# A running count in the focus, attention copies on ScalarE, the selection's chain on VectorE alone, and new instruction orders

## The chip, the cores and the metric

One core of a Trainium2 chip runs one program that works through a network of eight layers for four sequences. The metric is the device time of one execution in microseconds (us). Engines: PE is TensorE, DVE is VectorE, ACT is ScalarE, POOL is GpSimd, SP is the queue that issues most DMAs.

## The reference, cut to what matters

`x` is (4, 512, 256). Eight layers follow each other, each added to `x`; three of them meet the change.

```python
# layer 0, attention: 16 heads of 16, window 128, 16 global tokens, causal
scores = einsum(Q, K) / 4 + mask; out = softmax(scores) @ V

# layer 1, feed-forward: which 256 of 512 tokens take the heavy path
def step(ab, _):                      # 50 iterations
    a, b = ab
    a = logk - logsumexp(s + b)       # over the 512 tokens
    b = -relu(s + a)
scores = exp(s + a + b)
_, idx = top_k(scores, 256)           # light path for all, heavy path for idx

# layer 4, attention by a feature map: q and k each pass
x = abs(leaky_relu(x)) + 1e-6
x = softmax(log(x) * focusing_factor) * mean(x)      # over 256 channels
keep the 11 largest of each head's 16 values, zero the rest
```

## The kernel before

Each sequence of 512 tokens lies as four tiles of 128 tokens on the partitions. A sequence is a stage `b` of two halves: `first(b)` (layers 0 to 3) and `second(b)` (layers 4 to 7). Both are generators that yield at named pieces; every engine runs the same merged list of pieces. Stage 0 is `first(0)` alone, stages 1 and 2 merge `first(b)` with `second(b-1)` by the string `WEAVE` (f takes the next piece of the first lane, s of the second), and stage 3 merges `first(3)` and then `second(3)` with `second(2)` by `END`. So the order on each queue is written out by hand, and an engine that waits in one lane holds the other lane too.

Pieces of `first`: `k*`, `q*`, `v*` are projections; `u0` to `u39` are the attention of layer 0 in 36 units of two heads (or four heads' global rows, "G"); piece `u` multiplies scores for unit u on PE (L650, L646, L635), adds the mask and takes maxima on DVE (L1952), takes the exponential on ACT (L1569), turns unit u-2 on PE (L665) and copies it from PSUM to `PTs` (L1977, DVE), and multiplies unit u-4 with V (L699). The last softmax must have left the score bank before the next unit's scores are written there: in a merged stage one pair of banks serves all units.

`light`, `c0` to `c47`, `l1`, `e1` and so on, `rank` are the chain of layer 1: 4 rounds of 12 steps. A step needs the sum over 512 tokens of min(ev, level). DVE sums 4 columns per partition (L2033), PE adds the partitions with a 128x128 matrix of 1/k and one moving column (L863), and the next step reads the sum from PSUM. At a round's end ACT takes a logarithm and new exponentials (L1625, L1608). Beside each step PE does one piece of `dense_ffn` (L716, L739: 16 products of 512 columns, 4 and 32 of 256) and DVE one piece of `focus`, the feature map and the top 11 of k. `focus` holds the feature map negated, so that the five largest values of a head are the five smallest in size. It finds each head's 8 largest (64 MAX8 for the 128x1024 values of a sequence, L1885), sets places 5 to 7 of the eight to 1.0, which only the padding of each row to 19 columns holds (L1889), lets 64 MATCH_REPLACE (L1893) put zeros where the five values stand, and copies the result out of its padded rows (L1898): 11 values of 16 remain.

Pieces of `second`: `qf1` to `qf12` are `focus` for q, `t0` to `t16` are the tiles of a mixture of experts (12 products each), `a*` and `b*` are two softmax attentions, `m*` and `y7*` the last feed-forward. `keep_clock` issues bf16 products of 512 columns whose result nobody reads: in stage 0's attention, in stage 0's normalisations, and at the pieces of `ALONE`, the run of `f` at the end of `END`:

```python
ALONE = set(SECOND[-(len(END) - len(END.rstrip("f"))):])
normed_T(b, 7, h_, normed + 6, banks, fillers("xt7", 46))
```

## Time and profile before

| | |
|---|---|
| median of 3 runs | 1725.81 us (1722.31 to 1727.75) |
| the profiled execution | 1724.68 us, of which the span of the core is 1722.9 us |
| busy | PE 1551.7 us (90%), DVE 1101.9 us (64%), ACT 512.8 us (30%), POOL 218.2 us (13%) |
| stage 0 | from 0 to about 262 us |
| stages 1 and 2 | about 410 us each |
| stage 3 with its tail | from about 1079 us to the end |

Rows of PE count a float32 product twice (L863 has 96 rows for 48 products) and a transpose once. A row counts a product's time with its pipeline, so rows of PE overlap, and a PE that is busy is not always at full speed. PEclk is the granted clock as a share of 2.4 GHz: 0.50 is 1.2 GHz.

### The profile page before, as it was taken

What the parts mean: (1) busy time and instruction counts of PE and PEld (TensorE: products, weight loads), DVE (VectorE), ACT (ScalarE), POOL (GpSimd) and SP (SyncE); (2) the same over time, 40 slices, a digit from 0 to 9 for tenths busy, and PEclk for the clock granted to TensorE, in tenths of its full rate; (3) what the DMA queues carried; (4) which work ended last, traced back from release to release, by engine and by line L of the source; (5) the groups of instructions that cost most, each with busy time, mean ns of one, the idle gap of its engine ahead of it and who ended that gap; (6) DMA issues with size and microseconds to landing.
All of it is one profiled execution on the core that took longest, in us unless ns stands there. A gap on an engine that the chain in (4) does not pass through costs nothing.

```text
span 1722.9 us, 25327 instructions
## 1 busy us (share of the span) xinstructions
PE 1551.7 (90%) x8382; PEld 1041.7 (60%) x8382; DVE 1101.9 (64%) x4708; ACT 512.8 (30%) x1126; POOL 218.2 (13%) x339
## 2 busy tenths in 40 slices
PE   7998998889999799798999879888998978898898
PEld 3565555557866556456867546445667756685554
DVE  3655767775567875776466776677667676435552
ACT  2326113223352221323353221323342222222220
POOL 2001002020120211002020110200111020203010
PEclk9999999688999899788999999857899998899999
DMA  9000111035521103005641101100054430662100
GB/s 366 2 21 30 56 52 50 1 103 161 183 85 40 61 16 104 26 1 182 201 132 37 68 28 65 65 1 1 25 183 138 129 107 19 196 205 89 37 31 13
DMA packets 42464, 142.54 MB, mean 83 GB/s; under 512 B 4832, under 2 KB 20192, under 8 KB 39904
## 3 DMA queue, kind: packets, MB, share of 16 engines
q1 hardware_dynamic: 39264, 132.53, 22.8%
q0 software_dynamic: 3072, 8.39, 1.4%
q8 instruction: 69, 1.13, 0.3%
q14 instruction: 59, 0.48, 0.1%
HBM read 123.74 MB, written 17.17 MB: 82 GB/s over the span
## 4 chain that ended last, share of the span: by engine, by line
PE 73%; DVE 16%; ACT 4%; issue 3%; DMA 3%; POOL 2%; SPq 0%; DVEq 0%; POOLq 0%; ACTq 0%
PE ps L562 41%; PE ps L716 4%; PE ps L650 3%; PE ps L739 3%; PE ps L568 2%; PE ps L665 2%; PE ps L863 2%; PE ps L699 2%; DVE two L1893 2%; ACT one L1569 2%; PE ps L577 2%; PE ps L646 1%; PE ps L935 1%; DVE ps L1952 1%; DVE small L1784 1%
## 5 line engine op out<-in xcount | busy, mean ns | idle before, releaser
L562 PE MATMUL ps<-xnT,ring 128*128 128x512 f32 x544 | 252.0, 612 | 3.3 <-DVE two L1834 1.2
L1569 ACT ACTIVATE one<-ps,small 128x288 f32<-128x288 f32 (+2 forms) x256 | 104.9, 459 | 244.4 <-DVE small L1952 244.3
L562 PEld LDWEIGHTS ps<-xnT,ring 128*128 128x128 f32 x544 | 104.0, 195 | 121.6 <-issue 114.4
L562 PE MATMUL ps<-ring,two 128*128 128x256 f32 x516 | 130.4, 398 | 10.5 <-DVE two L2350 8.0
L1952 DVE CUSTOM_DVE_ANT_0 ps<-ps,constb 128x288 f32<-128x288 f32 (+2 forms) x256 | 99.5, 430 | 49.5 <-PE ps L650 36.5
L562 PE MATMUL ps<-two,ring 128*128 128x128 f32 (+1 forms) x768 | 113.3, 302 | 6.7 <-DVE two L2284 6.4
L1367 POOL TENSOR_SCALAR small<-small 128x4 f32<-128x4 f32 x44 | 12.9, 293 | 833.8 <-DVE small L1787 833.8
L562 PEld LDWEIGHTS ps<-ring,two 128*128 128x128 f32 x516 | 98.2, 199 | 30.6 <-DVE two L2350 9.7
L863 PEld LDWEIGHTS ps<-small,onesk 128*128 128x128 f32 x384 | 64.8, 191 | 76.8 <-DVE small L2033 53.4
L1977 DVE COPY one<-ps 128x512 f32<-128x512 f32 (+1 forms) x144 | 85.6, 595 | 39.5 <-PE ps L665 34.3
L650 PE MATMUL ps<-one 32*128 32x288 f32 (+1 forms) x384 | 76.0, 476 | 37.1 <-ACT one L1569 25.6
L562 PEld LDWEIGHTS ps<-two,ring 128*128 128x128 f32 x768 | 96.2, 197 | 17.9 <-issue 16.6
L665 PE MATMUL ps<-const,one 128*128 128x128 f32 x448 | 90.9, 328 | 0.5 <-ACT one L1569 0.5
L739 PE MATMUL ps<-ring,one 128*128 128x256 f32 x256 | 81.4, 411 | 0.0
L1827 DVE TENSOR_TENSOR x<-x,ps 128x512 f32<-128x512 f32 x56 | 38.3, 684 | 62.7 <-PE ps L562 62.5
L1502 ACT ACTIVATE two<-ps 128x256 f32<-128x256 f32 (+1 forms) x126 | 54.9, 444 | 77.3 <-PE ps L562 38.3
L650 PEld LDWEIGHTS ps<-one 32*128 32x128 f32 x384 | 36.0, 223 | 65.4 <-ACT one L1569 30.4
L863 PE MATMUL ps<-small,onesk 128*128 128x1 f32 x384 | 62.8, 233 | 14.1 <-DVE small L2033 13.4
L665 PEld LDWEIGHTS ps<-const,one 128*128 128x128 f32 x448 | 56.7, 162 | 29.6 <-issue 26.5
L562 PE MATMUL ps<-ring,one 128*128 128x256 f32 x300 | 71.4, 388 | 1.6 <-DVE one L1837 1.0
L2033 DVE TENSOR_SCALAR_CACHE_REDUCE small<-small,ps 128x4 f32<-128x4 f32 x176 | 38.6, 219 | 51.4 <-PE ps L863 49.7
L716 PE MATMUL ps<-one,ring 128*128 128x512 f32 x128 | 70.8, 652 | 0.0
(354 smaller groups left out, 2958.0 us busy)
## 6 DMA issues: line engine op xcount, KB each, us to landing
ring<-in_experts SPq DMA_DIRECT2D x60, 768.0 KB, 4.5
ring<-in_first SPq DMA_DIRECT2D x16, 1024.0 KB, 4.7
ring<-in_first SPq DMA_DIRECT2D x12, 768.0 KB, 4.3
ring<-in_wint SPq DMA_DIRECT2D x12, 768.0 KB, 4.2
ring<-in_second SPq DMA_DIRECT2D x8, 768.0 KB, 4.6
two<-slots_in SPq DMA_DIRECT2D x9, 640.0 KB, 6.0
slots_out<-two SPq DMA_DIRECT2D x45, 128.0 KB, 4.4
ring<-in_second SPq DMA_DIRECT2D x8, 512.0 KB, 3.8
```

Of the source, the lines that this page charges most:

```text
L562: ins = T.matmul(out_, lhs(k), rhs(k), start=start and k == ks[0], stop=stop and k == ks[-1])
L650: full(T.matmul(o[:, 0:WIN[qt]], q, Kf[r, g, WSTART[qt]:WSTART[qt] + WIN[qt]], start=True, stop=True), keys[j])
L665: ins = T.transpose(o[:, tok(j * len(blocks) + c)], probs[:, slot_of(u), j, start:start + P], ident)
L716: ins = T.matmul(o, heavy(m)[0][:, k, :], xhT[:, k, :], start=(k == 0), stop=(k == 1))
L739: ins = T.matmul(ot, hH[:, m, tok(t)], heavy(m)[1], start=False, stop=(m == 7))
L863: ins = T.matmul(chain[:, n:n + 1], onesk[:, :], rs[:, n % 2:n % 2 + 1], start=True, stop=True)
L1502: taken(A(dst, o if src is None else src(o), ACT.Copy), key)
L1569: taken(A(probs[:, slot_of(u), j, 0:WIN[qt]], psb((b, "S", u, j))[:, 0:WIN[qt]], ACT.Exp, bias=nm[:, u % 2, j:j + 1], scale=-1.0), (b, "S" ...
L1827: taken(V.tensor_tensor(xs, xs, got(dve, key), ALU.add), key)
L1952: V.tensor_tensor_reduce(out=o, in0=o, in1=KB("mask0")[:, WOFF[qt]:WOFF[qt] + WIN[qt]], scale=-1.0, scalar=BIG, op0=ALU.add, op1=ALU.min, ...
L1977: taken(V.tensor_copy(PTs[:, (u - 2) % 4, 0:w], o[:, 0:w]), (b, "PT", u - 2))
L2033: V.tensor_scalar(jc, ev, level, 0.0, ALU.min, ALU.add, accum_out=rs[:, n % 2:n % 2 + 1]).then_inc(rowsum_ready, 1)
```

## The change

Four edits. (1) The chain keeps the whole row of 512 exponentials on every partition (`krow`), and each step is one DVE instruction of 512 columns with an accumulator; the products with the ones matrix, their semaphores and the bank leave PE. ACT's exponentials of a round are of 512 columns. (2) `focus` drops the 64 MATCH_REPLACE8, the padding and the copy; it takes the fifth largest value of each head as a limit, and in whole-tile instructions subtracts it (POOL), counts ties with a running sum inside each head (a scan on DVE), compares (DVE) and multiplies (POOL). (3) The copies to `PTs` go from DVE to ACT. (4) `WEAVE` and `END` are new strings; with `END` ending in two f in place of nine, `ALONE` no longer holds `xt7`.

```diff
-                        ins = T.matmul(chain[:, n:n + 1], onesk[:, :], rs[:, n % 2:n % 2 + 1], start=True, stop=True)
...
+                yield "c25"
+                over_limit(0, b)
+                yield "c31"
+                sparse(0, b)
...
+            def over_limit(i, n):
...
+                g.tensor_tensor(f.above, f.z, f.top8[:, :, 4:5].broadcast_to([P, NT * NH, DK]), ALU.subtract).then_inc(over_ready[i], 1)
...
+            def sparse(i, n):
...
+                g.tensor_tensor(f.ym, f.above, f.z, ALU.mult).then_inc(sparse_ready[i], 1)
...
+                    if 2 <= u < NU + 2:
+                        w = 2 * P if UNITS[u - 2][0] in ("G", 0) else S
+                        copy((b, "PT", u - 2), PTs[:, (u - 2) % 4, 0:w], lambda o: o[:, 0:w])
...
-                        A(ev, ce, ACT.Exp).then_inc(ev_ready, 1)
+                        A(krow, krow, ACT.Exp).then_inc(ev_ready, 1)
...
-                for t in range(NT):
-                    for h in range(NH):
-                        ins = V.match_replace(yout[i][:, t, h, :], top8[i][:, t, h, :], yin[i][:, t, h, :], 0.0)
...
+                link(V.tensor_tensor(f.same, f.top8[:, :, 0:5], limit.broadcast_to([P, NT * NH, 5]), ALU.is_equal))
+                link(V.reduce_sum(f.drop, f.same, AX_X))
+                yield
+                dve.wait_ge(over_ready[i], n + 1)
+                link(V.tensor_scalar(f.count, f.above, 0.0, GRAIN, ALU.is_equal, ALU.mult))
+                link(V.scalar_tensor_tensor(f.count[:, :, 0], f.drop, -GRAIN, f.count[:, :, 0], ALU.mult, ALU.add))
+                link(V.tensor_tensor_scan(f.counts, within[:, :], f.counts, 0.0, ALU.mult, ALU.add))
+                V.tensor_tensor(f.above, f.count, f.above, ALU.is_gt).then_inc(kept_marked[i], 1)
...
-                    V.tensor_scalar(jc, ev, level, 0.0, ALU.min, ALU.add,
-                                    accum_out=rs[:, n % 2:n % 2 + 1]).then_inc(rowsum_ready, 1)
...
+                    ins = V.scalar_tensor_tensor(xlT[:, 0, :], krow, level[:, (n + 1) % 2:(n + 1) % 2 + 1] if n % ITERS else EXP_SHIFT,
+                                                 inv_k.broadcast_to([P, S]), ALU.min, ALU.mult,
+                                                 accum_out=level[:, n % 2:n % 2 + 1])
...
-                    if r not in (2, 3):
+                    if r not in (2, 3, 27, 28, 29):
```

The first place is DVE in stage 0's chain, where its third round begins (`small` holds the four columns, `one` the row, L2023 and L2020 open a round). Before:

```order
260 L2023 SCALAR_TENSOR_TENSOR small<-small 128x1
261 L2020 TENSOR_SCALAR small<-small 128x4
262 L2033 TENSOR_SCALAR small<-small 128x4
263 L2033 TENSOR_SCALAR small<-small,ps 128x4
264 L1885 MAX one<-one 128x8 x4
265 L1889 MEMSET one 128x64x3
266 L2033 TENSOR_SCALAR small<-small,ps 128x4
267 L1893 MATCH_REPLACE one<-one 128x19 x4
```

The same place in the changed kernel (L2043 is the step, L1910 to L1917 the new tail of `focus`; L1916 is the scan):

```order
223 L2036 SCALAR_TENSOR_TENSOR small<-small 128x1
224 L2033 TENSOR_SCALAR one<-one,small 128x512
225 L2043 SCALAR_TENSOR_TENSOR one,small<-one,small 128x512 x2
226 L1904 MAX one<-one 128x8 x4
227 L2043 SCALAR_TENSOR_TENSOR one,small<-one,small 128x512
228 L1910 TENSOR_TENSOR one<-one 128x320
229 L1911 TENSOR_REDUCE one<-one 128x64
230 L2043 SCALAR_TENSOR_TENSOR one,small<-one,small 128x512
231 L1914 TENSOR_SCALAR one<-one 128x1024
232 L1915 SCALAR_TENSOR_TENSOR one<-one 128x64
233 L1916 SCALAR_TENSOR_TENSOR one<-within,one 128x1024
234 L1917 TENSOR_TENSOR one<-one 128x1024
```

Each step grows from 4 to 512 columns and no longer reads PSUM, and the replacements, in groups of four between the steps, become six instructions.

The second place is PE in stage 1's chain. Before, one product with the ones matrix (L863) stands ahead of each piece of the dense path (L716):

```order
512 L716 MATMUL ps<-one,ring 128x512
513 L863 MATMUL ps<-small,onesk 128x1
514 L716 MATMUL ps<-one,ring 128x512
515 L863 MATMUL ps<-small,onesk 128x1
516 L716 MATMUL ps<-one,ring 128x512
517 L863 MATMUL ps<-small,onesk 128x1
518 L716 MATMUL ps<-one,ring 128x512
```

In the changed kernel the same pieces (now L726) stand between whole tiles of the mixture (L1053 turns a tile, L572 with 128 and 256 columns multiplies it):

```order
396 L726 MATMUL ps<-one,ring 128x512
397 L1053 MATMUL ps<-const,two 128x128 x2
398 L572 MATMUL ps<-two,ring 128x128 x8
399 L572 MATMUL ps<-ring,two 128x256 x2
400 L726 MATMUL ps<-one,ring 128x512
401 L1053 MATMUL ps<-const,two 128x128 x2
402 L572 MATMUL ps<-two,ring 128x128 x8
403 L572 MATMUL ps<-ring,two 128x256 x2
```

Tiles `t4` to `t16`, which stood in stage 1's attention and the pieces behind it (`t0` stood before `u29`), now stand in the chain, and the units `u12` to `u21` stand with nothing of the second lane but `qt` between them.

The third place is PE at the very end (`two` holds stage 2's last feed-forward, L568 are 46 products of `keep_clock`). Before:

```order
1522 L562 MATMUL ps<-xnT,ring 128x512 x4
1523 L562 MATMUL ps<-ring,two 128x256 x24
1524 L568 MATMUL ps<-constb 128x512 x46
1525 L577 MATMUL ps<-const,xn 128x128 x8
1526 L562 MATMUL ps<-xnT,ring 128x512 x24
1527 L562 MATMUL ps<-ring,one 128x256 x24
```

And in the changed kernel:

```order
1220 L572 MATMUL ps<-xnT,ring 128x512 x4
1221 L587 MATMUL ps<-const,xn 128x128 x8
1222 L572 MATMUL ps<-ring,two 128x256 x12
1223 L572 MATMUL ps<-xnT,ring 128x512 x24
1224 L572 MATMUL ps<-ring,two 128x256 x12
1225 L572 MATMUL ps<-ring,one 128x256 x24
```

The 46 products are gone, and stage 2's last 24 products (`y70`, `y71`) moved from ahead of the last transposes to behind them. On DVE the gated piece `m5` moved from ahead of `n6c` to behind `n7`.

## Rows read from the trace of the kernel before

**Rows 1.** The chain that ended last, by engine and by line

```profile
PE 73%; DVE 16%; ACT 4%; issue 3%; DMA 3%; POOL 2%; SPq 0%; DVEq 0%; POOLq 0%; ACTq 0%
...
by line: PE ps L562 41.0%; PE ps L716 3.6%; issue 2.9%; PE ps L650 2.9%; PE ps L739 2.9%; PE ps L568 2.4%; PE ps L665 2.4%; PE ps L863 2.1%; PE ps L699 1.7%; DVE two L1893 1.6%; ACT one L1569 1.6%; PE ps L577 1.5%; PE ps L646 1.3%; PE ps L9
```

**Rows 2.** Stretches: length, PE PEld DVE ACT POOL busy, PEclk, DMA

```profile
146.50:199.30 52.80, 49.57 (x206) 31.37 (x207) 33.59 (x307) 20.68 (x34) 0.00 (x0) 0.94 0.04 16
290.00:320.00 30.00, 21.16 (x182) 11.74 (x183) 26.12 (x240) 6.49 (x16) 0.67 (x1) 0.56 0.10 36
320.00:428.00 108.00, 99.81 (x702) 70.76 (x701) 69.51 (x244) 35.16 (x89) 13.08 (x26) 0.82 0.31 101
477.00:577.00 100.00, 94.47 (x412) 63.73 (x410) 67.65 (x394) 33.82 (x63) 12.21 (x14) 1.00 0.15 50
...
1157.80:1173.50 15.70, 14.59 (x89) 7.92 (x88) 9.40 (x31) 4.46 (x10) 0.71 (x3) 0.50 0.00 1
...
1256.00:1317.00 61.00, 59.64 (x315) 43.33 (x316) 38.34 (x319) 26.24 (x49) 7.04 (x7) 1.00 0.52 174
```

**Rows 3.** Timeline of stage 0's chain: one step's DVE instruction

```profile
197.50 0.22 DVE L2033 TENSOR_SCALAR_CACHE_REDUCE small<-small,ps 128x4 f32<-128x4 f32 x1 [0.56 <-PE ps L863]
```

**Rows 4.** PE groups from 477 to 577 us: busy, mean ns, idle before

```profile
L863 PE MATMUL ps<-small,onesk 128*128 128x1 f32 x96 | 15.1, 226 | 3.5 <-DVE small L2033 3.3
```

**Rows 5.** The stretch of one tile of the mixture in stage 1

```profile
451.81:454.72 2.91, 2.91 (x24) 2.80 (x23) 2.01 (x6) 1.88 (x6) 1.57 (x6) 1.00 0.24 99
```

**Rows 6.** Timeline of stage 0's ranking on DVE: 512 columns with accumulator

```profile
204.06 0.74 DVE L2075 SCALAR_TENSOR_TENSOR one<-one,small,constb 128x512 f32<-128x512 f32 x1
204.73 0.08 DVE L2075 DVE_READ_ACCUMULATOR one<-one,small,constb 128x1 f32 x1
```

**Rows 7.** DVE groups of the whole run, shapes kept apart

```profile
L1977 DVE COPY one<-ps 128x512 f32<-128x512 f32 x96 | 65.6, 684 | 33.5 <-PE ps L665 33.2
...
L2153 DVE TENSOR_TENSOR x<-x,one 128x1024 f32<-128x1024 f32 x4 | 4.9, 1224 | 0.1
...
L1868 DVE TENSOR_SCALAR one<-one,cols 128x1024 f32<-128x1024 f32 x5 | 3.8, 753 | 2.5 <-ACT one L1521 2.3
```

**Rows 8.** DVE groups of stage 3's chain, 1256 to 1317 us

```profile
L1893 DVE MATCH_REPLACE8 one<-one 128x19 f32<-128x19 f32 x64 | 9.7, 164 | 0.0
...
L2283 DVE SCALAR_TENSOR_TENSOR two<-two,ps 128x256 f32<-128x256 f32 x5 | 2.1, 421 | 7.5 <-ACT two L1688 7.5
```

**Rows 9.** Timeline of ACT at 472 us: an exponential of 512 columns

```profile
471.98 0.71 ACT L1599 ACTIVATE one<-one,small 128x512 f32<-128x512 f32 x1
```

**Rows 10.** Timeline of POOL and of DVE at 580 us

```profile
580.79 2.43 POOL L1485 TENSOR_TENSOR two<-two,rows 128x1024 f32<-128x1024 f32 x1
```

```profile
580.95 2.83 DVE L2075 SCALAR_TENSOR_TENSOR one<-one,small,constb 128x512 f32<-128x512 f32 x1
```

**Rows 11.** Timeline of two attention units with no second lane between

```profile
383.61 0.75 PE L650 MATMUL ps<-one 32*128 32x288 f32 x4 [0.96 <-ACT one L1569]
...
384.98 0.89 ACT L1569 ACTIVATE one<-ps,small 128x288 f32<-128x288 f32 x2 [1.35 <-DVE small L1952]
...
385.98 0.69 DVE L1977 COPY one<-ps 128x512 f32<-128x512 f32 x1 [0.68 <-PE ps L665]
...
386.02 0.51 PE L650 MATMUL ps<-one 32*128 32x288 f32 x2
```

**Rows 12.** Timeline of DVE in the last focus, alone on the chip

```profile
1409.08 0.17 DVE L1874 TENSOR_TENSOR small<-small 128x4 f32<-128x4 f32 x1
1409.28 1.31 DVE L1878 TENSOR_SCALAR one<-one,small 128x256 f32<-128x256 f32 x4
1410.62 4.99 DVE L1885 MAX8 one<-one 128x8 f32<-128x16 f32 x64
```

**Rows 13.** Timeline of PE, then of DVE, ahead of the last transposes

```profile
1675.41 10.09 PE L568 MATMUL ps<-constb 128*128 128x512 bf16 x46
```

```profile
1674.45 1.38 DVE L1795 TENSOR_SCALAR xn<-x,small 128x256 f32<-128x256 f32 x4 [1.05 <-POOL small L1368]
```

More of the change, by code:

```diff
@@ L293, in network @@
         lfin = sm(1)
-        ce = sm(NT)
-        ev = sm(NT)
-        jc = sm(NT)
-        rs = sm(2)
+        level = sm(2)
+        inv_k = sm(1)
         rk1 = sm(NT)
@@ L359, in network, with focus_space, heads @@
         PT1 = v3(ar.take(NT * 256), NT)
-        def focus_space(ar):
-            yin = ar.take(NT * NH * 19).rearrange("p (t h n) -> p t h n", t=NT, h=NH)
-            yout_ = ar.take(NT * NH * 19)
-            yout = yout_.rearrange("p (t h n) -> p t h n", t=NT, h=NH)
+        def focus_space(f, ar):
+            f.above = heads(ar.take(NT * D))
+            fa_ = ar.take(NT * D)
             fb_ = ar.take(NT * D)
-            top8 = fb_[:, 0:NT * NH * 8].rearrange("p (t h n) -> p t h n", t=NT, h=NH)
-            return yin, yout, v3(yout_[:, 0:NT * D], NT), v3(fb_, NT), top8
-        yin, yout, fa, fb, top8 = [None, None], [None, None], [None, None], [None, None], [None, None]
+            limit_ = ar.take(NT * NH * 6)
+            f.fa, f.fb, f.z = v3(fa_, NT), v3(fb_, NT), heads(fa_)
+            f.top8 = heads(fb_[:, 0:NT * NH * 8])
+            f.counts, f.count, f.ym = fb_, heads(fb_), heads(fb_)
+            f.same, f.drop = heads(limit_[:, 0:NT * NH * 5]), limit_[:, NT * NH * 5:]
+        def heads(ap):
+            return ap.rearrange("p (h n) -> p h n", h=NT * NH)
+        class Focus:
+            pass
+        focuses = (Focus(), Focus())
         ar = Area(one, ONE)
@@ L385, in network @@
         ar = Area(two_, TWO)
-        yin[1], yout[1], fa[1], fb[1], top8[1] = focus_space(ar)
+        focus_space(focuses[1], ar)
+        fa, fb = [f.fa for f in focuses], [f.fb for f in focuses]
         ym = fb
@@ L1455, in second @@
                 rstd_of(h_, normed, 1e-5)
-                yield "xt4"
-                got(pool, (b, "xT4", 0))
-                g.memset(yin[h_][:, :, :, 16:19], 1.0).then_inc(q_ones_ready, 1)
-                pool.wait_ge(q_ones_ready, b + 1)
+                focus = before(b, 1, 1)
+                yield "qf8"
+                over_limit(h_, focus)
+                yield "qf11"
+                sparse(h_, focus)
                 yield "n5"
@@ L1863, in larger_of, with focus @@
                 link(V.tensor_scalar(fsum[i], fsum[i], -1.0 / D, -1e-6, ALU.mult, ALU.add))
-            def focus(i, n, ones_set, ones):
+            def focus(i, n):
+                f = focuses[i]
+                limit = f.top8[:, :, 4:5]
                 dve.wait_ge(log_ready[i], n + 1)
@@ L2189, in second @@
                 larger_of(b, "q4", h_, before(b, 1, 1))
-                work = focus(h_, before(b, 1, 1), q_ones_ready, b + 1)
+                work = focus(h_, before(b, 1, 1))
                 for f in range(1, 13):
                     yield f"qf{f}"
-                    for _ in range(1 if f < 3 else 5 if f == 3 else 4 if f < 12 else 1):
+                    for _ in range({3: 5, 4: 4, 5: 4, 6: 4, 7: 4, 9: 0, 11: 0, 12: 0}.get(f, 1)):
                         next(work)
```

123 lines of the change are left out of this document (53 added, 70 removed).

## Prediction

> **What bounds the kernel now.** I read the chain that ended last first. PE holds most of it; the lines of dense products lead, the chain's product with the ones matrix (L863) has 2.1%, and the replacements of the last focus 1.6% [rows 1]. Then the stretches, since "PE 90% busy" is an average over unlike stages [rows 2]. The reader is to see four kinds:
> - the selection's chain, PE 49.57 of 52.80 us in stage 0, 94.47 of 100 in stage 1, 59.64 of 61 in stage 3, granted clock 0.94 to 1.00: PE-bound, DVE busy two thirds of it;
> - 290 to 320 us, attention beside the feature map of q: DVE 26.12 of 30, PE 21.16, granted clock 0.56: DVE-bound;
> - 320 to 428 us, attention beside other pieces: PE 99.81 of 108, granted 0.82;
> - 1157.8 to 1173.5 us, attention alone: PE 14.59 of 15.7 busy but granted 0.50. It is not held by products: it waits in a loop, and the low clock (1.2 GHz) stretches what it has.
>
> The single waits come third. A step of the chain on DVE is 0.22 us of work behind 0.56 us of waiting for L863, a pitch of 0.78 [rows 3]. L863 has 15.1 us of rows and 3.5 us of idle time ahead of them in stage 1's chain [rows 4].
>
> **(1) The chain's sum on DVE.** Removed: 48 products a stage (96 rows). Added: 48 DVE instructions of 512 columns with an accumulator. The nearest row, the same operation in the same shape, takes 0.74 us and its accumulator is read by +0.75 [rows 6]; the next linked instruction starts 0.03 later (1409.08 + 0.17, then 1409.28) [rows 12]. A step is 0.80 us, 48 are 38.4. A broadcast column as third operand is not in the trace; its bounds are 0.74 and, if the element rate were that of a two-input 1024-column operation at 1.224 [rows 7], 0.61, so I stay at 0.80. Each of the 3 inner rounds and the first costs: subtraction on 512 columns (half of 0.753 [rows 7], 0.4), hand-over, ACT's exponential of 512 at 0.71 [rows 9], the logarithm and two small steps: about 2.7, where DVE waits; three of them 8.1.
>
> *Stage 0.* Nothing of a second lane lies there. DVE's new sum: steps 38.4, rounds 8.1, scaling 0.8, row sums 1.2, small 0.4, products 1.3 [rows 12], MAX 4.99 [rows 12], the six new instructions 4.2 (part 2), last residual 1.4, and POOL's hold 4.2 (part 2): 65 against 52.80. **+12**, bounds +8 (no hold) to +18 (the scan at its dear bound, the rounds at 4 each). PE's work there, 49.57 − 15.1 = 34 us once the products are gone, at full clock and twice that at half, would become the bound only at half clock; it is then level with DVE.
>
> *Stages 1 and 2.* PE's time falls by the chain products: at most 15.1 + 3.5 = 18.6; at least a quarter of 2.1% of 1722.9, 9. I take 15, near the rows, since PE is full there. The check that DVE does not take over: a tile of the mixture is 2.91 us of PE [rows 5] and about 13 of them move into the chain, so PE there is 100 − 15 + 13 × 2.91 + 5 (g9, taken as less than two tiles) = 128; DVE is 67.65 less 10.6 (48 × 0.22), less the replacements, 9.7 by [rows 8] and a copy, plus 38.4, plus the new instructions 4.2, plus 0.84 a tile (two of 0.421 [rows 8]) = 11, plus hold 4.2, plus 2 for the rounds: 107. PE stays the bound by 21 us; a pitch of 0.80 + 21/48 = 1.24 would close it. **−15 each.**
>
> *Stage 3.* Here 61 us of PE against 38.34 of DVE. Tiles t6 to t8 and y80, y81 join, 5 × 2.9 = 15 of PE, so the same content was 61 + 15 = 76. DVE now: 38.34 − 10.6 − 10.4 + 38.4 + 4.2 + 4 + 4.2 + the rounds' 8.1 = 76. **0.**
>
> **(2) The focus.** Removed: 64 replacements, 9.7 us [rows 8], and a copy of 1024 columns (0.7). Added on DVE: a compare and a sum of 320 columns 0.9 (by the element from 1.224 [rows 7], rounded up), is-equal 0.75 [rows 7], ties 0.1, the scan, and a 1024-column compare 1.2 [rows 7]. The scan is not in the trace: one pass of a two-input operation is 1.22 us, two are 2.45; I take 1.2 in the sum with 2.45 as the end. Sum 4.2, net about 6 us less DVE work for each of 8 focuses. Where it hides: in the chain (PE covers it, or it is already in the sums above). Where it counts: the DVE-bound zone 290 to 320 of stages 1 and 2, and its like in stage 3.
>
> POOL's two new passes hold DVE. The row: at 580.95 an operation of DVE on 512 columns, 0.74 elsewhere, took 2.83 while POOL's 1024-column operation of 2.43 ran [rows 10]. In the new chain krow and the column are both in SBUF, so each of over_limit and sparse holds one step by about 2.1: 4.2 a chain. The Trainium skill, "SBUF — State Buffer", section "Who interferes with whom", says that such a two-SBUF-input operation and GpSimd reading SBUF exclude each other on a shared port pair; the trace agrees (2.83 against 0.74), and were there no such lock, stage 0 would come out 4 lower. The Trainium skill's "DVE: opcode table, instruction layouts, handler registers and perf-mode slots", section "6. Datapath and trigger behaviour", has the scan at half throughput: an estimate from it is 2.1 us, 0.9 dearer than mine in stage 0; no row of this case shows a scan.
>
> **(3) PT copies on ACT.** DVE loses 96 copies of 0.684 (65.6 us) [rows 7] and shorter ones, 0.42. In bare attention the loop is scores, maxima, exponential, scores: 386.02 − 383.61 = 2.41 us a unit [rows 11]; DVE's copy there started after 0.68 of idling, so it is not in the loop, and ACT has 0.89 in 2.41 and takes 0.6 more after its exponential. Worth nothing there; in stage 0 PE and its fillers cover it. It counts in the DVE-bound zone: ten copies, 4.2, with 6 of the focus is 10 of DVE's 26.12; the loop and the half clock take back half. **−5 each in stages 1 and 2**; in stage 3 the zone and the last attention pieces **−8**.
>
> **(4) The orders.** Tiles t4 to t16 leave attention for the chain. Units u12 to u21 stand bare, and PE there is less busy: the clock falls as at 1157.8. A unit costs 2.41 at full clock and, by 15.7 us for five, 3.1 at half [rows 2, 11]. I charge six units 0.65 each: **+4 each.** At the end 46 fillers, 10.09 us of PE, go from ahead of the last transposes, though the normalised rows were finished at 1675.8 (1674.45 + 1.38) [rows 13]; but y70 and y71, 10.6 of PE that had run earlier, now follow them and an idle PE may be at the low clock (2 to 4). **−1.** The last focus, alone with the kernel's tail behind it, is 5 shorter and two POOL passes (2.4 each) stand in its chain, in part beside u9 and joined: **−2.**
>
> Sum: +12 − 32 (two of −15 −5 +4) − 8 + 0 − 2 − 1 = −31 on the profiled 1724.7, which is 1.1 below the median of 1725.8. **1695.**
>
> **The rivals.**
> - *Better.* DVE no longer starves PE in attention, so that the granted clock rises there too. For: 320 to 428 is granted 0.82, and 290 to 320 0.56 only because DVE holds PE. Against: u12 to u21 lose the tiles that kept PE full. If half of what the clock costs in these 108 us (0.18 × 108 / 2 = 10) and 3 of the zone come back in two stages: another −25, 1670.
> - *Nothing.* Lanes couple: each queue waits in its order, the chain product leaves PE but PE then waits for DVE's step or ACT's copy. For: steps are linked, 0.80 against a PE piece of about 1.2. The 32 of stages 1 and 2 go, 1722 to 1726.
> - *Slower, the clock.* With t4 to t16 out of attention, 24 units in each of stages 1 and 2 stand at 1.2 GHz, 18 more than charged: 18 × 0.65 × 2 = +23; the zone's two 5s are stretched away, +10; stage 0 +5: 1733. For: the stretch at 1157.8 looks just so. Against: units u22 to u35 keep other pieces. It decides from about 24 such units a stage.
> - *Slower, DVE.* The step takes 1.1 or more (hold, broadcast operand, linked latency): at 1.3 that is 48 × 0.5 = 24 more in stage 0 and in stage 3, and DVE's 107 becomes 131 over PE's 128 in stages 1 and 2: 1695 + 54 = 1749. It decides from 1.1, where two times 14 eat the gain. Against: the 0.74 of [rows 6].
>
> **How the numbers follow.** Main case 0.51, its own range 1684 to 1706; better 0.18; nothing 0.10; the clock 0.13; DVE 0.08. Terms: stage 0 alone spans 10 us, L863's price 2 × 9.6, the attention zones 10: 1668 to 1732 leaves out some 2 in 10 (half of "DVE", ends of "better" and "clock"). What a measurement of this kernel can tell from no change is about 0.3%, 5 us. Faster: main, better and a little of nothing, 0.70; within: 0.10; slower: 0.20.
>
> **What would show each step.** Stage 0's chain, from light to rank, 60 to 70 us, with the step at 0.80 and no PE in its waits; two steps a chain of 2.5 to 3 beside POOL. In stages 1 and 2 the chain with its tiles at 125 to 131 us, PE busy over 95% at 1.00. Attention from 290: DVE below 60%, a unit at 2.4 to 3.1, the granted clock at 0.6 to 0.8. The last transposes within 2 us of the normalised rows. The prediction is wrong if a step's row is over 1.0, if bare units are not at the loop's pitch, if ACT (now with the copies) holds the exponentials back, or if PE in the chain waits for DVE.

## The result, and the profile after

The changed kernel takes 1735.47 us (median of 6 runs, 1729.64 to 1743.02) where the kernel before took 1726.66 (median of 6): ratio 1.0082, 95% interval 1.005 to 1.0115. It is slower by 9 us; 31 us faster was forecast. The profiled executions stand 11.0 us apart (1735.69 and 1724.68).

The chain that ended last, by engine, then by line, answers to [rows 1]: PE's share fell from 73% to 64%, DVE's rose, and the new step (L2043) leads its lines with 3.2%.

```profile
PE 64%; DVE 20%; ACT 6%; issue 4%; POOL 3%; DMA 3%; SPq 0%; DVEq 0%; POOLq 0%; ACTq 0%
...
by line: PE ps L572 38.9%; issue 4.2%; PE ps L660 3.6%; DVE one L2043 3.2%; PE ps L675 2.6%; ACT one L1592 2.2%; PE ps L726 2.0%; PE ps L709 1.9%; PE ps L587 1.8%; DVE small L1802 1.7%; PE ps L656 1.6%; DVE ps L1971 1.4%; PE ps L936 1.3%; P
```

The stretches of the changed kernel (columns as in [rows 2]): stage 0's chain, the q zone and the rest of attention of stage 1, stage 1's chain, in it the place where the gathered tiles are joined, and stage 3's chain.

```profile
146.20:207.80 61.60, 47.74 (x177) 30.67 (x177) 55.81 (x181) 21.76 (x34) 8.52 (x6) 0.89 0.11 39
300.30:330.00 29.70, 21.16 (x200) 11.97 (x202) 17.84 (x116) 11.51 (x35) 2.73 (x2) 0.68 0.10 36
330.00:442.00 112.00, 98.76 (x714) 68.97 (x711) 68.73 (x250) 51.00 (x116) 21.17 (x36) 0.90 0.19 67
446.50:577.40 130.90, 119.48 (x576) 88.43 (x576) 93.75 (x274) 47.39 (x97) 15.77 (x14) 0.96 0.39 124
...
500.00:525.00 25.00, 16.82 (x67) 13.05 (x66) 16.62 (x57) 5.68 (x8) 11.26 (x11) 0.81 0.26 87
...
1268.00:1342.90 74.90, 59.66 (x303) 48.03 (x303) 62.95 (x198) 30.62 (x58) 14.02 (x11) 0.91 0.50 167
```

DVE's busy time in the q zone fell from 26 to 18 us of 30. Its length fell by little: from the first masked maximum to that of unit `u12` it is 31.0 us before and 28.5 changed in stage 1, 30.9 and 29.4 in stage 2. The chain of stage 1 is full on neither engine, PE 119.48 and DVE 93.75 of 130.9, where PE alone had been full.

DVE's groups in stage 0's chain: the step, the scan, and the comparison of 320 columns beside POOL's pass.

```profile
L2043 DVE SCALAR_TENSOR_TENSOR one<-one,small 128x512 f32<-128x512 f32 x48 | 37.6, 782 | 6.5 <-ACT one L1630 5.6
...
L1916 DVE TENSOR_TENSOR_SCAN one<-within,one 128x1024 f32<-128x1024 bf16 x1 | 2.3, 2290 | 0.0
L1910 DVE TENSOR_TENSOR one<-one 128x320 f32<-128x320 f32 x1 | 2.2, 2170 | 0.0
```

The mean of 782 ns holds one step beside POOL's second pass. In the timeline that step is 2.70 us and its neighbour 0.75:

```profile
187.18 2.70 DVE L2043 SCALAR_TENSOR_TENSOR one<-one,small 128x512 f32<-128x512 f32 x1
...
189.93 0.75 DVE L2043 SCALAR_TENSOR_TENSOR one<-one,small 128x512 f32<-128x512 f32 x1
```

Stage by stage, each trace gives four stretches: attention from the first to the last masked maximum, the pieces from there to the chain's first step, the chain from its first to its last step on DVE, and the rest up to the next stage's attention (in stage 3 to the end). The differences of these marks, in us:

| | before | changed | all three edits, old orders | old edits, new orders |
|---|---|---|---|---|
| stage 0: chain | 52.0 | 62.1 | 62.1 | 52.0 |
| stage 1: attention + pieces behind it | 182.6 | 141.1 | 175.6 | 155.7 |
| stage 1: chain | 98.8 | 131.5 | 108.2 | 144.9 |
| stage 1: behind the chain | 129.1 | 134.8 | 130.1 | 135.4 |
| stage 2: attention + pieces | 178.1 | 146.4 | 178.8 | 153.1 |
| stage 2: chain | 99.1 | 131.7 | 108.0 | 143.9 |
| stage 2: behind the chain | 129.5 | 136.7 | 130.7 | 136.8 |
| stage 3: attention + pieces | 144.6 | 140.4 | 145.1 | 149.2 |
| stage 3: chain | 60.0 | 72.9 | 72.0 | 71.3 |
| stage 3: behind the chain | 406.9 | 393.7 | 398.6 | 400.1 |

The last two columns are the first experiment. Attention of stages 1 and 2 differs by up to 7 us between traces of like kernels (101.8 to 109.0 in new orders with the copies on ACT), so such a difference alone says nothing.

### The profile page after: what moved, and what is told of

Its sections match the earlier page's. It is cut to its first block, busy times and chain, and to the rows that moved or that the text cites. A ratio compares the mean times of both kernels' runs of the same rounds, so it can differ in the third digit from the quotient of the medians.

```text
span 1733.8 us, 23430 instructions
## 1 busy us (share of the span) xinstructions
PE 1497.0 (86%) x7937; PEld 1006.5 (58%) x7952; DVE 1099.7 (63%) x3572; ACT 583.2 (34%) x1270; POOL 255.8 (15%) x349
## 4 chain that ended last, share of the span: by engine, by line
PE 64%; DVE 20%; ACT 6%; issue 4%; POOL 3%; DMA 3%; SPq 0%; DVEq 0%; POOLq 0%; ACTq 0%
PE ps L572 39%; PE ps L660 4%; DVE one L2043 3%; PE ps L675 3%; ACT one L1592 2%; PE ps L726 2%; PE ps L709 2%; PE ps L587 2%; DVE small L1802 2%; PE ps L656 2%; DVE ps L1971 1%; PE ps L936 1%; PE ps L749 1%; PE ps L578 1%; PE ps L603 1%
## 5 line engine op out<-in xcount | busy, mean ns | idle before, releaser
L572 PE MATMUL ps<-xnT,ring 128*128 128x512 f32 x544 | 252.4, 614 | 13.3 <-DVE two L1852 10.6
L1971 DVE CUSTOM_DVE_ANT_0 ps<-ps,constb 128x288 f32<-128x288 f32 (+2 forms) x256 | 99.5, 430 | 152.2 <-PE ps L660 108.2
L572 PEld LDWEIGHTS ps<-xnT,ring 128*128 128x128 f32 x544 | 104.8, 197 | 133.1 <-issue 117.9
L2043 DVE SCALAR_TENSOR_TENSOR one<-one,small 128x512 f32<-128x512 f32 x192 | 151.5, 789 | 12.5 <-ACT one L1630 9.6
L1522 ACT ACTIVATE one<-ps 128x512 f32<-128x512 f32 (+2 forms) x226 | 103.0, 476 | 107.3 <-PE ps L603 26.4
L572 PE MATMUL ps<-ring,two 128*128 128x256 f32 x516 | 129.3, 396 | 8.7 <-DVE two L2365 7.4
L572 PE MATMUL ps<-two,ring 128*128 128x128 f32 (+1 forms) x768 | 114.0, 303 | 15.9 <-DVE two L2299 13.9
L572 PEld LDWEIGHTS ps<-ring,two 128*128 128x128 f32 x516 | 99.2, 200 | 27.9 <-DVE two L2365 9.0
L572 PEld LDWEIGHTS ps<-two,ring 128*128 128x128 f32 x768 | 96.0, 198 | 29.8 <-issue 27.7
L587 PE MATMUL ps<-const,xn 128*128 128x128 f32 x224 | 37.7, 322 | 47.4 <-DVE xn L1813 47.4
L675 PEld LDWEIGHTS ps<-const,one 128*128 128x128 f32 x448 | 57.8, 166 | 33.2 <-issue 30.9
L572 PE MATMUL ps<-ring,one 128*128 128x256 f32 x300 | 69.6, 382 | 1.4 <-ACT one L1522 0.8
L726 PE MATMUL ps<-one,ring 128*128 128x512 f32 x128 | 62.2, 612 | 8.3 <-ACT one L1637 8.3
L749 PE MATMUL ps<-ring,one 128*128 128x256 f32 x256 | 66.9, 399 | 0.0
L587 PEld LDWEIGHTS ps<-const,xn 128*128 128x128 f32 x224 | 30.3, 164 | 59.3 <-issue 39.5
```

Of the source, the lines that this page charges most:

```text
L572: ins = T.matmul(out_, lhs(k), rhs(k), start=start and k == ks[0], stop=stop and k == ks[-1])
L587: ins = T.transpose(o[h][:, tok(t)], xn[half][:, t, h * P:(h + 1) * P], ident)
L675: ins = T.transpose(o[:, tok(j * len(blocks) + c)], probs[:, slot_of(u), j, start:start + P], ident)
L726: ins = T.matmul(o, heavy(m)[0][:, k, :], xhT[:, k, :], start=(k == 0), stop=(k == 1))
L749: ins = T.matmul(ot, hH[:, m, tok(t)], heavy(m)[1], start=False, stop=(m == 7))
L1522: taken(A(dst, o if src is None else src(o), ACT.Copy), key)
```

## Experiments

**Edits and orders apart.** Both are one kernel with the other's two strings, `WEAVE` and `END`:

```diff
-WEAVE = ("ffffsffsffffsffsfffssffffffsfffssfffsfsfssfsssffffsffffffsfsfsfffsffsfsffssssfffffsfffsfffssfffffsfs"
...
+WEAVE = ("fffffsfffsffsffsffssffffsfsffssffsfsfsffsfssfsffsfsffsffsfsfsfssssfssfsfsfffffssfsfsfsfsfsfsfsfsffsf"
...
```

> The changed kernel with WEAVE and END of the kernel before (so that xt7 has its fillers again). Theory A, the edits themselves don't pay, since the chain becomes bound by VectorE where PE has no tiles of the mixture to work on: stage 0's chain +10, stage 3's chain from 60 to about 72, the chains of stages 1 and 2 level at about 100 (PE 85, VectorE 101), attention zones -5 each, so about 1731 us, no more than 0.5% above before. Theory B, the edits pay and the new orders lose it again: about 1700 us.

> The kernel before with WEAVE and END of the changed kernel, no other edit. Theory A (the orders move work but are about neutral): the chain of stages 1 and 2 grows by 13 tiles of 2.91 us to 138 us or more and attention shrinks by as much less 4 us each, the end gains up to 10 us by the missing fillers: 1725 to 1735 us. Theory B (the orders lose what the edits gain): 1750 us or more.

Measured: 1751.21 us, ratio 1.0147 (1.0114 to 1.0181), and 1788.59 us, 1.0391 (1.0352 to 1.0429). The first is 20 us above theory A: the chains of stages 0 and 3 came as it said (62.1 and 72.0), those of stages 1 and 2 took 108 and not 100, and stage 2's attention gave nothing back. The second is theory B's, by far. By the ratios, in us of 1726: with the old orders the edits cost 25, with the new ones they give 53 (1.0391 to 1.0082); the new orders cost 67 on the old edits and give 11 on the new. Neither part has a price of its own: it differs by 78 us with what it stands on. (The new orders are without the 46 fillers at the end, so what those are worth is counted with the orders.) In the old orders stage 1's chain with the edits is PE 85.6 and DVE 89.5 busy of 108.2 us:

```profile
481.00:589.20 108.20, 85.59 (x315) 56.45 (x313) 89.52 (x267) 34.59 (x62) 19.40 (x17) 0.93 0.18 59
```

PE has lost its products and runs short; the moved tiles fill that room (some 41 us of PE work in for 23 us of time). The old edits in the new orders have no such room and pay 45 to 46.

**The copies alone.** Three lines of ScalarE's stream in place of four of VectorE's:

```diff
+                    if 2 <= u < NU + 2:
+                        w = 2 * P if UNITS[u - 2][0] in ("G", 0) else S
+                        copy((b, "PT", u - 2), PTs[:, (u - 2) % 4, 0:w], lambda o: o[:, 0:w])
```

> The kernel before with the copies to PTs on ScalarE, nothing else. My prediction's term: 4.2 us of VectorE in each of three VectorE-bound zones, so -6 to -12 us, 1715 to 1720. Rival: the copy on ScalarE stands ahead of the next unit's exponential in ScalarE's queue and lengthens the loop scores, maxima, exponential: no gain or up to +10 us.

Measured: 1717.47 us, 0.9949 (0.9927 to 0.9971): 6 to 9 us gained, the term's size. ScalarE does not hold the exponentials back.

**The copies back on VectorE in the changed kernel**, the reverse edit:

> The changed kernel with the copies to PTs back on VectorE. With the old orders the copies on ScalarE were worth 6 us alone and 15 us beside chain and focus. Theory (new orders lay attention bare, where the copy on VectorE stands ahead of the next maxima): 20 to 35 us slower than the changed kernel, 1755 to 1770. Rival: 6 to 15 us, 1741 to 1750.

Measured: 1762.19 us, 1.0231 (1.0193 to 1.0268), 26 us slower than the changed kernel by the ratios, within its theory's range, but not for its reason. The theory was that the copy delays the maxima in bare attention. The bare units, though, keep their pitch there: in both kernels the scores from `u12` on run at half clock (1.22 us for four rows) and a few units later are back at full clock. PE of the changed kernel, scores of two units (L656):

```profile
346.81 0.70 PE L656 MATMUL ps<-one 32*128 32x256 f32 x4 [0.40 <-ACT one L1592]
...
349.04 0.70 PE L656 MATMUL ps<-one 32*128 32x256 f32 x4 [0.94 <-ACT one L1592]
```

A unit is 2.23 us at 0.70 for the four rows, which is full clock; with the copies on VectorE the pitch is 2.23 again (350.77 to 353.00).

The marks say where the time went. Of the 30 us between the two traces some 10 lie in the four attentions, and 5.6 in each of stages 1 and 2 lie behind the last masked maximum. There the new orders put `s5`, the arithmetic that assigns tokens to tiles, between `u36` and `u37`, and on DVE the last copy stands behind its small instructions (414.8 to 419.6). PE waits 3.52 us for that copy and then goes on at half clock (0.57 granted from 420.4 to 428.0); with the copy on ACT it waits 0.84 and stays at full clock. Copies on VectorE, DVE's last two copies and PE:

```profile
414.16 0.69 DVE L1993 COPY one<-ps 128x512 f32<-128x512 f32 x1
...
419.64 0.69 DVE L1993 COPY one<-ps 128x512 f32<-128x512 f32 x1
```

```profile
420.44 0.77 PE L704 MATMUL ps<-one 128*128 128x128 f32 x2 [3.52 <-DVE one L1993]
```

And the same products in the changed kernel:

```profile
410.70 0.46 PE L704 MATMUL ps<-one 128*128 128x128 f32 x2 [0.84 <-ACT one L1522]
```

In the old orders, where `s5` stands between `u21` and `u22`, the same stretch is 52.2 us with the copies on either engine (the next experiment has that kernel). So this is one case of the coupling above: the new place of `s5` made the copies on DVE dearer by some 11 us in stages 1 and 2. The rest was not followed.

The same scores with the old edits in the new orders (L646):

```profile
346.08 1.22 PE L646 MATMUL ps<-one 32*128 32x256 f32 x4 [0.51 <-ACT one L1569]
...
349.29 1.22 PE L646 MATMUL ps<-one 32*128 32x256 f32 x4
```

3.21 us, each group of four at 1.22: 1.2 GHz. So with all the old edits the half clock lasts longer: those units are still in it when the changed kernel has left it. That is more than the copies do, since with the copies alone put back the same units are at full clock.

**Chain alone, focus alone, and both** (old orders, copies on VectorE):

```diff
-                    V.tensor_scalar(jc, ev, level, 0.0, ALU.min, ALU.add,
-                                    accum_out=rs[:, n % 2:n % 2 + 1]).then_inc(rowsum_ready, 1)
+                    ins = V.scalar_tensor_tensor(xlT[:, 0, :], krow, level[:, (n + 1) % 2:(n + 1) % 2 + 1] if n % ITERS else EXP_SHIFT,
+                                                 inv_k.broadcast_to([P, S]), ALU.min, ALU.mult,
+                                                 accum_out=level[:, n % 2:n % 2 + 1])
```

> The kernel before with the chain on VectorE and the focus by a running count, copies still on VectorE, old orders. If the copies on ScalarE are neutral, the same as all_edits_old_orders within 3 us; if they help, it is 6 to 12 us slower than that; if they cost, faster.

> The kernel before with the selection's chain on VectorE alone, focus, copies and orders as before. Theory: VectorE bounds every chain, since in the old orders it has 48 x 0.80 us of steps beside 10.6 us fewer replacements than PE has products; with the 64 replacements (10 us) still in it, stage 0's chain +16 to +20, stages 1 and 2 +12 to +18 each, stage 3 +18 to +22: 1785 to 1800 us. Rival (the focus carries half of the 43 us): 1740 to 1750 us.

> The kernel before with the focus by a running count, all else as before. Theory: in the chains PE is the bound and VectorE's saving is hidden; the attention zones and the last focus gain: -4 to -12 us, 1712 to 1720. Rival: POOL's two passes hold VectorE or come late, so that the focus costs: +5 us or more.

Measured: both 1766.24 us, 1.0228 (1.0198 to 1.0259), 15 us above the same with the copies on ScalarE, so that these help here more than alone; chain alone 1750.68, 1.0148 (1.0117 to 1.0179); focus alone 1747.80, 1.0144 (1.0105 to 1.0184). The chain alone lengthened every chain, as its theory said, but by half of what it said or less (stage 0's chain 62.5 us, stages 1 and 2 103.7, stage 3 70.4), and its time is at the rival's 1750 and not at 1785. The focus alone was a miss for the theory: I expected 4 to 12 us gained, and it lost about 23, as the rival had it. The chains grew by 33 us in sum (58.3, 107.5, 107.1, 70.3), where I had held a shorter DVE for hidden, and the rest gave some 12 back. Stage 0's chain from 176 us, the kernel before, then focus alone:

```profile
176.00:198.50 22.50, 20.99 (x102) 14.05 (x102) 17.77 (x186) 4.18 (x5) 0.00 (x0) 1.00 0.01 2
```

```profile
176.00:205.00 29.00, 23.57 (x97) 17.64 (x95) 13.54 (x54) 2.94 (x4) 4.32 (x2) 0.76 0.00 1
```

DVE works less, and the stretch is longer, at a lower clock. DVE's timeline of that kernel shows what stands between steps:

```profile
176.21 2.12 DVE L1925 TENSOR_TENSOR one<-one 128x320 f32<-128x320 f32 x1
178.36 0.49 DVE L1926 TENSOR_REDUCE one<-one 128x64 f32<-128x320 f32 x1
...
179.15 0.70 DVE L1929 TENSOR_SCALAR one<-one 128x1024 f32<-128x1024 f32 x1
179.88 0.27 DVE L1930 SCALAR_TENSOR_TENSOR one<-one 128x64 f32<-128x64 f32 x1
180.18 2.29 DVE L1931 TENSOR_TENSOR_SCAN one<-within,one 128x1024 f32<-128x1024 bf16 x1
182.51 1.23 DVE L1932 TENSOR_TENSOR one<-one 128x1024 f32<-128x1024 f32 x1
```

**Is it the lump, or POOL?** First every long instruction in a piece of its own; then the same without POOL's passes, which go to DVE.

```diff
                 link(V.tensor_scalar(f.count, f.above, 0.0, GRAIN, ALU.is_equal, ALU.mult))
+                yield
                 link(V.scalar_tensor_tensor(f.count[:, :, 0], f.drop, -GRAIN, f.count[:, :, 0], ALU.mult, ALU.add))
+                yield
                 link(V.tensor_tensor_scan(f.counts, within[:, :], f.counts, 0.0, ALU.mult, ALU.add))
+                yield
```

> The focus by a running count alone (old orders), but its four last instructions (is-equal, ties, scan, is-greater: 4.5 us in one piece) each in a piece of its own, a step of the chain between any two. Theory, the lump: PE's product of the chain waits 4.8 us for the step behind the lump, PE idles, and the granted clock then falls to half for the rest of the chain (0.76 from 176 to 205 us): at least half of the 21 us come back, 1725 to 1737 us. Rival, it is POOL's hold and wait, not the lump: 1744 to 1750 us.

> The same with the copies to PTs on ScalarE. If the two edits add up, 6 us below focus_spread; rival, the copies gain more where VectorE has the new focus (15 us were measured with chain and focus): 10 to 15 us below it.

> focus_spread (old orders, focus by a running count alone, one instruction a piece) with POOL's two passes on VectorE, each in a piece of its own. Theory, the hold starts it: in focus_spread the 320-column comparison took 2.11 us beside POOL's pass, PE's chain product waited 1.90 us, and the granted clock was then 0.50 for 17 us, so that the step's pitch was 1.28 for 0.79. Without POOL's pass no such gap comes: 1722 to 1731 us. Rival, any added pass of 1 to 2.3 us on VectorE between two steps does it (the scan): 1737 us or more.

Measured: 1741.83 us, 1.0126 (1.0095 to 1.0157); 1738.21, 1.0084 (1.0054 to 1.0114); 1740.78, 1.0115 (1.0082 to 1.0149). Spreading the lump shortened the four chains by 10 us in the traces (56.4, 106.4, 103.4 and 66.9), but the time by no more than 3 to 6, and the intervals of focus alone and focus spread overlap; 1741.83 is in neither of that run's ranges. POOL's hold explains nothing that can be measured: its theory fell and its rival, any long pass between two steps, held. (The 1.90 us in that theory is DVE's wait for the product; PE's own wait for the held step was 2.01.) The copies add their usual gain. The hold itself is real. A stretch and three steps of focus_spread behind it, then two passes and a step of focus_spread_no_pool:

```profile
176.10:193.10 17.00, 15.49 (x44) 12.27 (x45) 7.38 (x27) 2.94 (x4) 2.35 (x1) 0.50 0.00 1
```

```profile
179.54 0.22 DVE L2070 TENSOR_SCALAR_CACHE_REDUCE small<-small,ps 128x4 f32<-128x4 f32 x1 [1.90 <-PE ps L877]
180.82 0.22 DVE L2070 TENSOR_SCALAR_CACHE_REDUCE small<-small,ps 128x4 f32<-128x4 f32 x1 [1.05 <-PE ps L877]
182.10 0.22 DVE L2070 TENSOR_SCALAR_CACHE_REDUCE small<-small,ps 128x4 f32<-128x4 f32 x1 [1.05 <-PE ps L877]
```

```profile
177.54 0.49 DVE L1916 TENSOR_TENSOR one<-one 128x320 f32<-128x320 f32 x1
...
182.16 2.29 DVE L1925 TENSOR_TENSOR_SCAN one<-within,one 128x1024 f32<-128x1024 bf16 x1
...
189.69 0.22 DVE L2064 TENSOR_SCALAR_CACHE_REDUCE small<-small,ps 128x4 f32<-128x4 f32 x1 [1.05 <-PE ps L877]
```

Without POOL the comparison is 0.49 and not 2.12 us. The Trainium skill, "SBUF — State Buffer", section "Who interferes with whom", names the lock that this shows, and the runs add that taking it away changed no time here. But a pitch of 1.28 (1.05 of waiting, 0.22 of work), PE's pace at 1.2 GHz, comes in both, only later without POOL. The reading that fits all three runs, argued from these rows and not tried apart: in the kernel before, DVE waits 0.56 us a step for PE [rows 3], and four replacements (0.6) nearly fit in there: a step's pitch with four of them is 0.86 (182.10 to 182.96) against 0.79 without, so 64 of them cost the chain about 1 us. A pass of 1.2 to 2.3 us does not fit; PE, whose next product waits for the step, idles, and its clock is granted at half for some time after. The 10 us of saving were taken from free slots, and the 7 to 8 us of new passes were in good part put on the path. One more thing can be read here: the half clock lasted 17 us in focus_spread and 6.5 (187.7 to 194.2) without POOL, and stage 0's chain is as long in both (56.4 and 57.0). The run without POOL had 2.4 us of passes more on DVE, so this does not price the half clock, but it is not the whole price either.

**A cheaper step?** In the changed kernel one operand in place of two, and a scaling of one column:

```diff
-                                                 inv_k.broadcast_to([P, S]), ALU.min, ALU.mult,
-                                                 accum_out=level[:, n % 2:n % 2 + 1])
...
+                                         ALU.min, ALU.add, accum_out=total))
+                    ins = V.tensor_scalar(level[:, n % 2:n % 2 + 1], total, 1.0 / K_EFF, None, ALU.mult)
```

> The changed kernel, the step made by a single-operand operation of 512 columns with an accumulator and a scaling of one column behind it. Theory (POOL's pass holds only an operation of VectorE with two operands in SBUF, and the element rate of a single operand is higher): the step falls from 0.80 to about 0.5 + 0.12, no step beside POOL's passes is over 1.2 us; about 6 us less in stage 0 and 3, 2 to 5 less in stages 1 and 2: 1715 to 1725 us. Rival (the linked latency, not the row, makes the step): 0.85 to 0.95 a step, 1740 us or more.

Measured: 1750.27 us, 1.0154 (1.012 to 1.0188). Slower; the rival held, with another reason than it gave. The row of the wide operation is no shorter, and the small one comes on top: a step of 0.98.

```profile
195.90 0.74 DVE L2044 TENSOR_SCALAR_CACHE_REDUCE one<-one,small 128x512 f32<-128x512 f32 x1
196.57 0.08 DVE L2044 DVE_READ_ACCUMULATOR one<-one,small 128x1 f32 x1
196.69 0.15 DVE L2046 TENSOR_SCALAR small<-small 128x1 f32<-128x1 f32 x1
196.88 0.75 DVE L2044 TENSOR_SCALAR_CACHE_REDUCE one<-one,small 128x512 f32<-128x512 f32 x1
```

One part of the theory held: POOL's second pass, 2.35 us from 190.26 on, ran beside these steps and held none. The longest row of a single-operand step is 0.75 in the whole run, where the two-operand step has 2.70. But the 2 us a chain that this saves are less than the 0.18 a step that it costs. The new step lengthens the chains of stages 0 and 3 by 6 and 4 us and leaves those of stages 1 and 2 where they were (131.8, 132.3): with its tiles the chain of stages 1 and 2 is not held by the step.

**POOL's passes on DVE, in the changed kernel**

> The changed kernel with POOL's two passes (subtraction and product of 1024 columns) on VectorE, 1.2 us each. Theory, the hold: POOL's pass costs a step of VectorE about 2.1 us more, its own pass there 1.2, and no wait for POOL remains: 1 us less in each chain, none over 3 us: 1728 to 1735 us. Rival, the two passes are more work on the engine that bounds: +2.4 us in each of 8 focuses, 1745 us or more.

Measured: 1740.98 us, 1.0124 (1.0092 to 1.0156), between theory and rival. The chains moved by about 1 us. Against the changed kernel's 1.0082 (1.005 to 1.0115) the intervals overlap: the hold, 3.6 us in stage 0's chain (2.17 for 0.49, and 2.70 for 0.75), costs about what the passes cost on DVE.

**Two waits that the new order makes.** PE of the changed kernel where stage 1's tiles are joined:

```profile
509.28 3.62 PE L572 MATMUL ps<-ring,ctxT 128*128 128x256 f32 x16
512.73 0.59 PE L749 MATMUL ps<-ring,one 128*128 128x256 f32 x2
521.51 1.94 PE L587 MATMUL ps<-const,xn 128*128 128x128 f32 x8 [8.18 <-DVE xn L1813]
```

PE has nothing for 8.18 us while DVE waits for the gathered rows, adds and normalises them. Behind the chain PE waits 5.58 us for `n6b` (the first products there, L603), whose 4.2 us of DVE stood inside the chain before:

```profile
584.31 0.90 PE L603 MATMUL ps<-const,two 128*128 128x128 f32 x3 [5.58 <-DVE two L1830]
```

Two edits of `WEAVE`: `joined_later` puts five pieces of the chain ahead of `joined`; `n6b_earlier` puts `b5` and `n6b` ahead of the last three steps:

> The changed kernel with l2, e2, c24 to c26 ahead of joined in WEAVE. Theory (the new order leaves PE without work while joined waits for the gather, 8.2 us idle at 513 to 521 us): 3 to 5 us back in each of stages 1 and 2, 1725 to 1730 us. Rival (the wait moves to the next piece, since n6a and what follows on PE come no earlier): no change within 3 us.

> The changed kernel, WEAVE with b5 and n6b ahead of c45, c46, c47. Theory, the 5.7 to 7.2 us that are lost between the chain's end and the next attention are PE's wait of 5.98 us for n6b, which in the new order stands behind the last step: 3 to 6 us back in each of stages 1 and 2, 1724 to 1730 us. Rival: n6b's 4.2 us of VectorE then delay the steps as much, no change within 3 us.

Measured: 1750.75 us, 1.0166 (1.0129 to 1.0203), and 1741.02, 1.0126 (1.0089 to 1.0163). Both theories fell; `joined_later` is slower than the changed kernel beyond both intervals. In joined_later PE's idle time before the same products grew from 8.18 to 16.82 us, since the five pieces hold the focus's long passes, all DVE time ahead of `joined`:

```profile
531.79 0.45 PE L587 MATMUL ps<-const,xn 128*128 128x128 f32 x1 [16.82 <-DVE xn L1813]
```

In n6b_earlier what lies behind the chain fell from 134.8 to 128.2 us and the chain grew from 131.5 to 138.0: the wait was moved, not removed. So neither wait goes away by moving pieces past it. That is not because DVE is full in the chain: the cheaper-step run put some 9 us more on it (48 times 0.18) and the chains of stages 1 and 2 grew by under 1 us. What is short is DVE's time just ahead of `joined` and `n6b`; this is argued from the rows, and no run made those pieces themselves shorter.

**The end.** copies_only, with `xt7` out of `ALONE` and nothing else:

```diff
-ALONE = set(SECOND[-(len(END) - len(END.rstrip("f"))):])
+ALONE = set(SECOND[-(len(END) - len(END.rstrip("f"))):]) - {"xt7"}
```

> The kernel before with the copies to PTs on ScalarE and without the 46 fillers ahead of the last transposes. My term for the end was -1: the transposes come 9.5 us earlier, but y70 and y71, m0 to m5 may run at the low clock. Theory: 3 to 6 us below copies_only. Rival, the clock takes it all back: 0 to +5 us.

Measured: 1703.17 us, 0.9895 (0.9861 to 0.993). The transposes that had stood behind 46 fillers now follow the last real products at once, at full clock (1.04 us for eight):

```profile
1654.98 10.60 PE L562 MATMUL ps<-ring,two 128*128 128x256 f32 x48 [1.05 <-DVE two L1840]
1665.41 1.04 PE L577 MATMUL ps<-const,xn 128*128 128x128 f32 x8
```

From the start of these last real products to the end of the span it is 48.0 us; with the copies alone, where the fillers stand between, it is 57.9 (1649.50 to 1707.4), as in the kernel before (1664.98 to 1722.9). So the 46 fillers, 10.09 us of PE, cost 9.9, nearly their whole length, and the two ratios agree (0.9949 to 0.9895, 9 us of 1726). That is more than the theory's 3 to 6: nothing behind them came to run at the low clock. In the changed kernel PE idles 7.76 us there and the same eight transposes take 1.94, half clock, since `y70` and `y71` come behind them; from the transposes of `n6c` on (1660.68, and 1645.65 before) it gains 4.1.

```profile
1675.36 3.60 PE L572 MATMUL ps<-xnT,ring 128*128 128x512 f32 x8
1686.72 1.94 PE L587 MATMUL ps<-const,xn 128*128 128x128 f32 x8 [7.76 <-DVE xn L1813]
```

**The parts that helped, and q's focus.** copies_no_last_fillers with the running count for q alone, where no chain stands beside it, k with its replacements:

> copies_no_last_fillers with the focus by a running count for q only (in attention and in the tail, where no chain runs beside it); k keeps the replacements. Theory: the tail -5.4 us as in focus_only_old_orders, attention zones -1 to -3 each: 1692 to 1698 us. Rival (POOL's two passes and their hold cost what they save): 1701 to 1706 us.

Measured: 1705.43 us, 0.9901 (0.9865 to 0.9936), the same as without it, so the rival held. The best version is the kernel before with the copies on ScalarE and without the last fillers: 1.05% below before, 1.9% below the changed kernel by the two ratios.

## Why the prediction was wrong

The forecast was 1695 us, the range 1668 to 1732, the time 1735. The step that failed is the price of the new orders, +4 us a stage: by the old edits in the new orders it is +25 and +27. In the marks of the traces, my terms and what they measured:

| | forecast | measured |
|---|---|---|
| stage 0, up to stage 1's attention | +12 | +10.4 |
| stage 1 | −16 | −3.1 |
| stage 2 | −16 | +8.2 |
| stage 3 and the end | −11 | −4.6 |

- **Stage 0's chain, right.** +12 forecast, 52.0 to 62.1 in the chain. The step is 0.75 with its hand-over beside it, 0.80 from one to the next as forecast; no PE stands in its waits. POOL's hold was 3.6 in two places, where I had 4.2, and the first of them fell on the 320-column comparison and not on a step. One size was off: I took 1.2 for the scan, and it is 2.29, near the dear bound of 2.45. So the total is right in part by luck: the scan was 1.1 too small, and the sum of 65 is still 3 above the 62.1 that came. The Trainium skill's "DVE: opcode table, instruction layouts, handler registers and perf-mode slots", section "6. Datapath and trigger behaviour", from which I had estimated 2.1, was the nearer; the trace agrees with its half throughput.
- **"−15 each", mis-sized, but not the main error.** Thirteen tiles of 2.91 and `g9` of 3.4 (474.01 to 477.45 in the kernel before) bring 41 us of PE work into the chain; it grew by 32.7 and 32.6, so 8.6 came off. Against the old edits in the new orders the chain is 13.4 and 12.2 shorter, near the 15. I had PE over 95% busy at 1.00; it is 91% at 0.96. The check ahead of it, PE 128 against DVE 107, compared sums of busy time. Neither engine was full (119.48 and 93.75 of 130.9): within the chain there are places where PE waits for DVE (the join, 8.18 us) and others where DVE waits, and a sum over 128 us sees neither.
- **"+4 each" for the orders, the step that failed.** I took moved PE work as neutral, out of attention and into the chain at its own length, and charged only bare units at half clock. The old edits in the new orders show that move by itself: 25 to 27 us a stage out of attention, 45 to 46 us into the chain, 6 to 7 behind it, +25.5 and +27.2 in sum where I had +4. The edits then took off 29 and 19 in the same orders, by the marks of single traces, against the 20 forecast; so this one term is off by 22 and 23, where the miss is 19 us a stage on average. Moved work pays only where PE has room. The 6 to 7 us behind the chain, which I had at nothing, are there in both kernels with new orders; they come from pieces of DVE that the order takes out of PE's cover.
- **"−5 each" and "−8" in attention.** The copies gave 6 to 9 us alone and 26 in the changed kernel, but 11 of these behind attention, at `s5`. The q zone got 2.5 and 1.5 us shorter (DVE is 17.84 busy of 29.7 there and PE 21.16, as before), and stage 0's attention 1.7, where I had nothing. Stage 3's attention and the pieces behind it fell by 4, about what `y80` and `y81` took with them; the 8 did not come.
- **"Where it hides: in the chain", false for the focus.** I priced the new instructions by their sum against the old sum. What counts in a chain is the length of each between two steps, against the wait of 0.56 that is free. In the old orders this costs 33 us in four chains, 23 with the passes spread. In the new orders it can't be told from the rest.
- **The end, better than forecast.** −13.2 behind stage 3's chain, of which 8.7 are three tiles that moved into the chain: −4.5 where −3 was said. The fillers' removal is worth 9.9 by itself, with `y70` and `y71` kept in front; with those behind the transposes, as in the changed kernel, 4.1 is left, where I had −1.

Of the rivals, "nothing" came nearest, with 1722 to 1726: it had PE wait for DVE once the chain's product is gone, and the 32 us of stages 1 and 2 lost. But the waits found are at the join and at `n6b`, not at the steps. "DVE" had the wrong condition: not a step of 1.1 or more, but in the old orders too little PE work beside a step of 0.80, and passes that don't fit between steps. In the new orders a step of 0.98 left the chains of stages 1 and 2 as they were. "The clock" did not decide: attention from 330 us is granted 0.90, 0.82 before, though the units `u12` to `u15` ran at 0.51 (333.2 to 345.2). What stays open: stage 2 lost 11 us more than stage 1, of which 10 lie in attention (130.7 to 102.5 us in stage 1, 126.3 to 108.1 in stage 2), and like traces differ there by 6 to 7 in either kernel, so it may be no effect at all; and how much of the focus's price in the chains is the idle time and how much the half clock behind it.

## What to carry to other kernels

A dependent chain on one engine leaves a short free slot at each step; price work beside it by the length of each instruction against that slot, not by its sum, and don't trade many short ones for a few long. Work moved between two stretches is worth its busy time only if its engine is full in both: cost an order and an edit together, try the four corners (both edits and orders, old and new) before trusting a sum, and look at what a short hand-over copy now stands behind on its engine. Try each part alone as well: here two small parts, the copies and a filler, gave all of the gain that was found.
